# Where VectorE combines the last two blocks of expert outputs

### What does this kernel compute?

```python
x = x + gnn(layernorm(x), adj, ...)          # 32 graphs of 256 nodes, D = 128
x = x + ffn(layernorm(x), ..., edge_index)   # 524288 edges
# ffn: a graph attention over the edges gives each node scores for 4 experts,
topk_s, topk_i = jax.lax.top_k(scores, 2)
w = jax.nn.softmax(topk_s, axis=-1)
for ei in range(4):
    g = jnp.where(topk_i == ei, w, 0.0).sum(-1)                      # gate, 0 for two of the four
    hh = gelu(x @ W1[ei] + b1[ei])
    out = out + g[..., None] * (hh @ W2[ei] + b2[ei])                # combine
```

### What does the change do?

Block 10 is combined behind `add_sum` of block 9, ahead of `weights(3)`; block 11 takes block 10's old place, between `lowest` and `take_bank`; nothing stands between `take_bank` and `merge` in the last part. Parts 1 and 2 are as they were, and so are the work and the order of the blocks.

```diff
                 if g == PARTS - 1:
                     for b in (block_of(g - 1, 3), block_of(g, 0), block_of(g, 1)):
                         add_sum(b)
+                    combine(block_of(g, 2))
                 weights(g)
                 values(g)
                 remainder(2 * g)
...
                 if g:
-                    combine(block_of(g, 0 if g < PARTS - 1 else 2))
+                    combine(block_of(g, 0 if g < PARTS - 1 else 3))
                 take_bank(2 * g)
                 take_bank(2 * g + 1)
-                if g:
-                    combine(block_of(g, 1 if g < PARTS - 1 else 3))
+                if 0 < g < PARTS - 1:
+                    combine(block_of(g, 1))
                 merge(g)
                 gating(g)
```

### What does the profiler show before the change?

The page is one execution under the profiler, slowest core; times in us unless marked ns, Lnnn a source line. Parts: engine busy times, 40 slices in busy tenths (PEclk is TensorE's granted clock), DMA queues, the critical chain, the costliest instruction groups (busy, mean ns, idle before and its releaser), DMA issues. The chain is left out here.

```text
span 1078.4 us, 15875 instructions
## 1 busy us (share of the span) xinstructions
PE 753.9 (70%) x4636; PEld 626.1 (58%) x4636; DVE 851.2 (79%) x2684; ACT 454.1 (42%) x1146; POOL 641.0 (59%) x595
## 2 busy tenths in 40 slices
PE   0103788889999969959999999999994303534323
PEld 0102666778888858748888888888883202221123
DVE  7998678858888869996999910788887598988388
ACT  1007778866666546525555555000001303336223
POOL 2003334447777760277777777888888777777400
PEclk9999889989999969989999999655555555566656
DMA  7001011112232112212222211000000202344401
GB/s 248 8 15 28 27 33 47 48 41 62 60 61 59 19 11 43 81 30 87 69 68 87 79 38 10 7 7 7 7 6 9 48 8 68 96 140 111 113 19 40
DMA packets 72795, 55.14 MB, mean 51 GB/s; under 512 B 32535, under 2 KB 65434, under 8 KB 72733
## 3 DMA queue, kind: packets, MB, share of 16 engines
q1 hardware_dynamic: 56204, 48.72, 14.3%
q0 software_dynamic: 16384, 5.54, 6.2%
q10 hardware_dynamic: 144, 0.20, 0.0%
HBM read 36.65 MB, written 17.76 MB: 50 GB/s over the span
## 5 line engine op out<-in xcount | busy, mean ns | idle before, releaser
L592 POOL DMA_INDIRECT sb_arena<-table,sb_arena x384 | 446.3, 1162 | 163.4 <-issue 116.7
L576 POOL DMA_INDIRECT sb_late<-lists,sb_window_at x128 | 128.3, 1003 | 51.2 <-issue 42.0
L773 PE MATMUL ps_four<-sb_late 128*128 128x64 bf16 x1064 | 136.4, 301 | 4.7 <-DVE sb_late L1435 0.7
L1433 DVE TENSOR_TENSOR sb_late<-sb_far_lo,sb_iota_lo 128x1792 bf16<-128x1792 bf16 x76 | 83.0, 1092 | 68.8 <-PE ps_four L773 65.6
L773 PEld LDWEIGHTS ps_four<-sb_late 128*128 128x128 bf16 x1064 | 122.4, 143 | 18.5 <-DVE sb_late L1435 14.6
L746 PE MATMUL ps_four<-sb_we,sb_arena 128*128 128x128 f32 x1024 | 131.3, 281 | 0.0
L746 PEld LDWEIGHTS ps_four<-sb_we,sb_arena 128*128 128x128 f32 x1024 | 119.1, 191 | 14.6 <-issue 14.6
L738 PE MATMUL ps_H<-sb_x2nT,sb_we 128*128 (+1 forms) x512 | 124.2, 387 | 0.9 <-DVE sb_be_parts L1226 0.9
L980 ACT ACTIVATE sb_arena<-ps_H,sb_be_c 128x256 f32<-128x256 f32 x256 | 106.7, 471 | 31.7 <-PE ps_H L738 29.9
L554 POOL TENSOR_TENSOR sb_root<-sb_var,sb_nhalf 128x6 f32<-128x6 f32 x15 | 20.2, 1346 | 153.6 <-DVE sb_var L1297 85.6
L738 PEld LDWEIGHTS ps_H<-sb_x2nT,sb_we 128*128 128x128 f32 x512 | 94.8, 195 | 11.8 <-DVE sb_be_parts L1226 1.0
(11 more groups left out here) (283 smaller groups left out, 1427.7 us busy)
## 6 DMA issues: line engine op xcount, KB each, us to landing
outputs<-sb_arena SPq DMA_DIRECT2D x24, 512.0 KB
sb_arena<-outputs SPq DMA_DIRECT2D x12, 1024.0 KB, 6.4
sb_arena<-in_adj SPq DMA_DIRECT2D x32, 256.0 KB, 2.9
sb_arena<-table,sb_arena POOLq DMA_INDIRECT x384, 2.8
sb_x2nT<-in_L_ffn_edge_index SPq DMA_DIRECT2D x8, 512.0 KB, 7.6
sb_xs<-in_x SPq DMA_DIRECT2D x32, 128.0 KB, 2.7
out_x<-sb_xs SPq DMA_DIRECT2D x12, 256.0 KB, 2.6
sb_late<-lists,sb_window_at POOLq DMA_INDIRECT x128
```

What stands on the lines that cost most here:

```text
L576: pool.indirect_dma_start(bk.bitcast(i32)[:, p * WINDOW:(p + 1) * WINDOW], None, lists, bass.IndirectOffsetOnAxis(ap=window_at[:, p:p + 1] ...
L592: pool.indirect_dma_start(rows[:, g, c, o, :], None, table[0:M, :], bass.IndirectOffsetOnAxis(ap=idxT[:, at:at + 1], axis=0), bounds_check ...
L773: last = nc.tensor.matmul(ps_F, hot_lo[k][:, :, c], hot_hi[k][:, :, c], start=(first and c == 0), stop=(end and c == FB - 1))
L1433: V.tensor_tensor(hot_lo[k], far_lo[:, bass.ds(b * FB, FB)].unsqueeze(1).to_broadcast([P, P, FB]), iota_lo[:, :, :], ALU.is_equal)
```

### How long did it take before?

| what | value |
|---|---|
| median of three runs | 1079.8 us |
| profiled execution: time, span | 1080.15 us, 1078.4 us |
| busy in the span: VectorE, TensorE matmul, GpSimd, ScalarE | 79%, 70%, 59%, 42% |
| the first instruction on the last part's gathered rows (ScalarE) | waits 12.95 us for the gather's DMA, starts at 1013.32 us |
| the last gather of the part on GpSimd | 1010.60 to 1011.60 us |
| VectorE's merge of the last part | starts at 1047.37 us, no wait |
| VectorE's last instructions (`combine_kept`) | 1063.99 to 1074.58 us |

### Did it help?

About level: a run takes 0.24% less time than it did.

The changed kernel took 1078.58 us against 1081.2 us for the kernel before (medians of 14 runs each; 1074.13 to 1081.05 and 1076.78 to 1082.68). The ratio is 0.9976, 95% interval 0.9966 to 0.9986: faster by 2.6 us, 0.24%. The forecast was a gain of 4.0 us, 0.37% (1079.8 to 1075.8; the 1079.8 is the median of the first three runs of the kernel before). The profiled execution took 1078.19 us, span 1076.4 us.

What follows compares the result with a forecast made beforehand. The prediction took the gather to bound the kernel ahead of the last part's weights and VectorE from there on. 1079.8 - 4.3 = 1075.5 us, with 0.3 us given back for a held gather: 1075.8 us, range 1072.8 to 1079.0.

Steps and rivals of the forecast that it cites:

- The wait that hides the combine: Ahead of the last part's weights VectorE idles 10.79 us; block 10's combine would end there between 1009 and 1013 us.
- What leaves the chain: From the last part's weights to the end, one combine of 16 VectorE instructions goes; all behind it comes 4.29 us earlier.
- Block 11 covers the banks: In block 10's old place, at 1035.18 us, block 11's combine still covers TensorE's sums for the banks; no separate size given.
- The held gather: Ahead of the last part's weights, a gather beside the combine may lengthen by 2.1 us; 0.3 us allowed in the likeliest case.
- The landing: Between last gather and weights: a longer gather moves the rows by as much; no separate term for a later landing.
- the prediction's worst case: Ahead of the weights, three gathers slowed by 2.1 us each: 6.3 us lost against 4.3 won, about 1082 us.

### Why was the prediction right in its main mechanism and wrong in what it gives back?

The change made the kernel faster by 2.6 us (ratio 0.9976, 0.9966 to 0.9986) where 4.0 us were forecast. The main cause of the gain is the combine of block 10, 16 VectorE instructions of 4.3 us together, which left the chain that ends the kernel (4.23 us went there). The main cause of the shortfall, as the traces show it, is that in its new place this combine holds one of GpSimd's last gathers, on which that chain waits (1.06 us), and that its store delays the last rows (0.78 us).

- **The wait that hides the combine.** The prediction said that VectorE has 10.79 us of idle time ahead of the last part's weights, and that the combine fits there even if its load lands late. It did: it waited 0.95 us for its load, which landed 7.4 us after its issue, and 6.98 us of idle time were left behind it.
- **What leaves the chain.** The forecast was 4.29 us. From the first instruction of the weights to the end of the span the time went from 62.77 to 58.54 us, 4.23 us. Nothing else there came to set the end.
- **Block 11 covers the banks.** The prediction let block 11's combine cover TensorE's sums in the PSUM banks. Right as well: with block 10 moved and block 11 left behind the reading of the banks, VectorE waited 1.96 us for these sums, the stretch from the weights on shrank by 2.12 us only, and the kernel was no faster (ratio 1.0001, 0.9985 to 1.0018).
- **The held gather, the step that failed.** The prediction named it, a gather of 3.11 us beside such a combine in the kernel before, and put 0.3 us for it into the sum. It measured 1.06 us in the changed kernel's first trace and 1.32 in a second (2.06 and 2.32 us where a gather takes 1.00). The trace of the kernel before had a better price: of its four combines beside gathers one more held a gather, for 2.56 us, and two held none.

```profile
902.31 4.28 DVE L1711 SCALAR_TENSOR_TENSOR sb_xs<-sb_arena,sb_gates,sb_xs 128x128 f32<-128x128 f32 x16
904.90 2.56 POOL L592 DMA_INDIRECT sb_arena<-table,sb_arena  x1 [0.30 <-issue]
```

That is (2.11 + 1.56) / 4 = 0.9 us for a combine on the mean. No combine held more than one gather, so the three in a row of the prediction's worst case did not occur. The hold is shown by the length: with eight more instructions of the same kind behind the combine, in time that VectorE had to spare, the gather took 5.21 us, until 0.87 us after the last of them, as it ends 0.87 us after the combine without them. With the combine broken by pauses (three waits of an instruction on the one just ahead) the gathers of the last part took at most 1.13 us. The Trainium skill, SBUF — State Buffer, section "SBUF: two separate sides", describes the port pair that VectorE and GpSimd share as an exclusive lock, and says that a DMA issued from GpSimd waits while VectorE runs an instruction in a 2-port performance mode, because its descriptors can't be written; for an instruction with two SBUF inputs, as those of the combine are, it names only a GpSimd instruction that reads SBUF. The traces agree that the gather waits: when held, it ended 0.87 us after VectorE's run in both traces of the changed kernel. The page has the lock last for one instruction; here the gather waited through up to 16 of 0.27 us in a row. That it is this lock which holds the gather no run here shows.
- **The landing, the step that was left out.** The prediction took the gather's end for the rows' arrival. In the changed kernel ScalarE could start on the last rows 2.50 us after the last gather instead of 1.72, 0.78 us more, because the store of block 10 now moved beside them. Two kernels whose combine is broken by pauses, and whose last gather ends 1.01 us after it, show this: with the store at once it was 2.87 us, with the store held back 1.71. It is not that store alone: with pauses in all combines and the store held back, it was 3.15 us while other blocks were still moving, and 1.71 us once the load of block 10 was issued about 10 us earlier.

By the first trace the sum would have read 4.23 - 1.06 - 0.78 = 2.4 us; 2.6 were measured, and that a single trace comes so near is in part luck. The two losses are shown in traces; as times they are at the edge of what can be told. Putting the combine where no gather runs, in the wait behind the weights, gave a ratio of 0.9966 (0.9952 to 0.9981) though 1.0 us less left the chain, and giving the block to ScalarE and TensorE gave 0.9960 (0.9945 to 0.9975), the whole forecast, against 0.9976 (0.9966 to 0.9986) for the change; the intervals overlap. What one held gather costs on average over executions stays open: gathers beside a combine were held by nothing to 2.1 us in single traces, and with eight added instructions, which lengthened the held gather by 3.15 us in the traces, the median was only about 1 us above that of the change alone, inside the intervals.

With block 10 on ScalarE and TensorE, block 11 split between the wait behind the weights and the wait for the banks, pauses in the other combines and the load of block 10 issued earlier, the kernel took 1071.46 us against 1080.59 (ratio 0.9923, 0.9905 to 0.9942).

### What carries over to other kernels?

Idle time of an engine is free only if the engine for which it waits is not slowed by what is put there: look in the trace for the waited-for engine's instructions at every place where they stand beside the same kind of work, and put the price that they show into the sum. When GpSimd's gathers set the pace, break runs of VectorE instructions with short waits (0.37 us more per combine freed up to 2.0 us of gather), or give the work to another engine. A stretch that ends with a DMA's landing also needs quiet queues: move large loads and stores ahead of the last small ones.

### What did the runs show of the hardware that was not expected?

- A gather is not slowed by VectorE in proportion: those begun early beside a combine took 1.00 to 1.14 us, and one of the next stood still until 0.86 to 0.88 us after the run's end (1.00 us in two cases), for 1.24 to 5.21 us. Which one is not set by its start alone: beside the first combine of part 1 the gather begun 2.59 us into it took 2.56 us in five traces and 1.00 in seven. The second combine of a part held none in 22 of 24 cases, for instance that at 966.44 us in the kernel before. Why is open.
- Waiting until the end of the run is shown for the combine's short instructions only. Beside six instructions of 1.2 us each, without idle time between them (988.06 to 994.95 us in the kernel before, the building of `hots_of`), two gathers took 1.96 and 1.97 us, and the first ended at 992.42, well inside that run.
- A wait on the instruction just ahead, three times in a run of 16, was enough to let GpSimd in (longest gather 1.13 us in the last part, 1.27 us in any).
- The first gather began anywhere from 446.1 to 451.6 us in the traces of the kernels, long ahead of any edit; single times of one kernel spread over some 6 to 7 us, and a difference of 1 us shows only in the parts of a trace, not in a time.
